# Six bunches of one-hots moved from VectorE to ScalarE, and tile 0's turning moved, in a DLRM tower kernel

### What is the reference?

```python
e = jnp.stack([tbl_0[ids[:, 0]], ..., tbl_26[ids[:, 26]]], axis=1)   # 2048 x 27 x 128
z = _L0_rec_ref(e, 27)                  # einsum('bnd,bmd->bnm'), the 351 pairs i < j
h = jnp.concatenate([z, dense_ctx], axis=1)          # 351 + 16
h = jnp.maximum(h @ W_top1 + b_top1, 0.0)            # 512
h = jnp.maximum(h @ W_top2 + b_top2, 0.0)            # 256
y = h @ W_top3
```

### What was edited?

ScalarE makes the bunches 3, 7, 11, 15, 19 and 23 of the one-hots (of 152 bunches) in place of VectorE: a pass for each chunk that writes the distance |row number - id|, and one pass over the bunch that writes relu(1 - distance). Tile 0's rows are turned, and copied by ScalarE, one bank ahead of every two bunches of unit 1's first ten, where it was all five banks after unit 0's seventh pick; the first `place_picked` of tile 0 come among them.

```diff
+BY_SCALAR = [3, 7, 11, 15, 19, 23]
-TURN_EARLY = 6
...
+            def one_hots(i):                                    # ScalarE
+                u, k, chunks = bunch(i)
+                n, at = len(chunks), i // BUNCHES
+                act.wait_ge(ids_loaded[at % ID_SLOTS], 16 * (at // ID_SLOTS + 1))
+                act.wait_ge(onehot_used, i - RING + 1)
+                for c, chunk in enumerate(chunks):
+                    op = nc.scalar.activation(onehot[:, i % RING, c, :], ids_of[:, at % ID_SLOTS, :], ACT.Abs,
+                                              bias=row_of[:, chunk:chunk + 1], scale=-1.0)
+                op.then_inc(distance_ready, 1)
+                act.wait_ge(distance_ready, made_by_scalar(i + 1))
+                nc.scalar.activation(onehot[:, i % RING, 0:n, :], onehot[:, i % RING, 0:n, :].bitcast(F32), ACT.Relu,
+                                     bias=1.0, scale=-1.0).then_inc(onehot_by_scalar, 1)
...
             for k in range(FIRST_PICK[1]):                      # ScalarE
                 if k + 2 < NP:
                     split_high(k + 2)
+                if BUNCHES * (k + 1) + 1 in BY_SCALAR:
+                    one_hots(BUNCHES * (k + 1) + 1)
                 copy_picks(BUNCHES)
-                if k == TURN_EARLY:
-                    for j in range(NB):
-                        copy_turned(0, j)
             act.wait_ge(weights_loaded, 16 * (PARTS + 4))
-            place_picked(0, 0)
-            place_picked(0, 1)
-            for slot in range(SLOTS):
-                copy_picks(bunches_in(0)[slot])
+            for j in range(NB):
+                copy_turned(0, j)
+                if j == 1:
+                    one_hots(BY_SCALAR[-1])
+                copy_picks(bunches_in(0)[2 * j])
+                copy_picks(bunches_in(0)[2 * j + 1])
+                if j == 2:
+                    place_picked(0, 0)
+                elif j == 3:
+                    place_picked(0, 1)
...
             def one_hots(i):                                    # VectorE
+                if i in BY_SCALAR:
+                    return
...
-                    pe.wait_ge(onehot_ready, i + 1)             # TensorE, in picks
+                    if i in BY_SCALAR:
+                        pe.wait_ge(onehot_by_scalar, made_by_scalar(i + 1))
+                    else:
+                        pe.wait_ge(onehot_ready, i + 1 - made_by_scalar(i))
...
             for k in range(FIRST_PICK[1]):                      # TensorE
                 picks(BUNCHES)
-                if k == TURN_EARLY:
-                    for j in range(NB):
-                        turn_rows(0, j)
             pe.wait_ge(weights_loaded, 16 * (PARTS + 4))
-            for slot in range(SLOTS):
-                picks(bunches_in(0)[slot])
+            for j in range(NB):
+                turn_rows(0, j)
+                picks(bunches_in(0)[2 * j])
+                picks(bunches_in(0)[2 * j + 1])
```

More of the change, by code:

```diff
@@ L41, with made_by_scalar @@
 SLOTS_BEFORE_LAST_RUN = 5
+def made_by_scalar(count):
+    return sum(1 for i in BY_SCALAR if i < count)
 def bunches_in(n):
@@ L169, in build @@
         turned_filled, turned_copied = sem("turned_filled"), sem("turned_copied")
-        onehot_ready, onehot_used = sem("onehot_ready"), sem("onehot_used")
+        onehot_ready, onehot_used, onehot_by_scalar = sem("onehot_ready"), sem("onehot_used"), sem("onehot_by_scalar")
+        distance_ready = sem("distance_ready")
         pick_copied, picked_placed = sem("pick_copied"), sem("picked_placed")
@@ L236, in load_ids @@
                 if i >= ID_SLOTS:
-                    sp.wait_ge(onehot_ready, BUNCHES * (i - ID_SLOTS + 1))
+                    done = BUNCHES * (i - ID_SLOTS + 1)
+                    sp.wait_ge(onehot_ready, done - made_by_scalar(done))
+                    if made_by_scalar(done) > made_by_scalar(done - BUNCHES):
+                        sp.wait_ge(onehot_by_scalar, made_by_scalar(done))
                 sp.dma_start(ids_of[:, i % ID_SLOTS, :],
@@ L559, in turn_pairs @@
                 if pairs_bank(n) is numbers:
-                    pe.wait_ge(onehot_ready, BUNCHES_IN_ALL)
+                    pe.wait_ge(onehot_ready, BUNCHES_IN_ALL - len(BY_SCALAR))
                 elif results_before(n) > 0:
```

### What did one profiled run look like?

How to read it: one execution, slowest core, us unless ns; L and a number is a source line. 1 busy time by engine, 2 the same in 40 slices (tenths; PEclk the granted TensorE clock), 3 DMA queues, 4 the chain that set the end, 5 groups by cost and what they waited for, 6 DMA issues and landing times.

```text
span 379.6 us, 13453 instructions
## 1 busy us (share of the span) xinstructions
PE 344.2 (91%) x6084; PEld 301.2 (79%) x6084; DVE 224.1 (59%) x195; ACT 170.8 (45%) x295; POOL 267.4 (70%) x284
## 2 busy tenths in 40 slices
PE   0766799999999999999999999999999999959947
PEld 0765688988888889888888889888888889738836
DVE  4799897966575848575565848475556756011010
ACT  3334424554543545364535445363544444624622
POOL 5777777777777777777777777777777777777300
PEclk9999999999999999999999999999999999969978
DMA  7987744333332353324332353325332332221100
GB/s 180 291 261 265 172 107 106 87 101 91 79 86 71 70 112 83 85 66 112 82 85 73 74 107 82 84 66 111 86 78 73 81 85 58 52 57 52 36 4 0
DMA packets 25453, 36.51 MB, mean 96 GB/s; under 512 B 8731, under 2 KB 19236, under 8 KB 25397
## 3 DMA queue, kind: packets, MB, share of 16 engines
q0 software_dynamic: 8960, 18.37, 19.4%
q1 hardware_dynamic: 15860, 16.13, 16.8%
q10 hardware_dynamic: 576, 1.16, 1.0%
HBM read 35.63 MB, written 0.01 MB: 94 GB/s over the span
## 4 chain that ended last, share of the span: by engine, by line
PE 86%; issue 4%; ACT 3%; DVE 2%; DMA 2%; POOL 2%; DVEq 0%; SPq 0%; ACTq 0%
PE pick L533 24%; PE pick L534 19%; PE layer L595 17%; PE dots L550 11%; PE turned L513 9%; PE pick L595 4%; POOL rows L225 2%; ACT packed L348 2%; PE layer L565 2%; DMA ids_of<-in_picked_ids 1%; DVE onehot L469 1%; DMA rows<-in_tbl,index 1%; PE numbers L565 1%; ACT pickedT L326 1%; DVE lo L478 1%
## 5 line engine op out<-in xcount | busy, mean ns | idle before, releaser
L225 POOL DMA_INDIRECT rows<-in_tbl,index x272 | 259.6, 954 | 85.4 <-issue 81.1
L469 DVE TENSOR_TENSOR onehot<-ids_of,numbers 128x1024 fp32r<-128x1024 int32 (+1 forms) x152 | 188.7, 1257 | 99.6 <-PE pick L534 94.7
L533 PE MATMUL pick<-onehot,hi 128*128 128x256 f32 x632 | 172.1, 306 | 20.0 <-DVE lo L478 10.7
L534 PE MATMUL pick<-onehot,lo 128*128 128x256 f32 x632 | 158.7, 285 | 0.0
L533 PEld LDWEIGHTS pick<-onehot,hi 128*128 128x128 f32 x632 | 121.7, 193 | 27.7 <-issue 10.0
L534 PEld LDWEIGHTS pick<-onehot,lo 128*128 128x128 f32 x632 | 122.3, 193 | 0.2
L326 ACT COPY pickedT<-pick 128x256 f32<-128x256 f32 x76 | 28.4, 374 | 77.4 <-PE pick L534 77.4
L313 ACT COPY eT<-turned 128x512 f32<-128x512 f32 (+2 forms) x80 | 49.4, 622 | 26.0 <-PE turned L513 25.1
L550 PEld LDWEIGHTS dots<-eT 128*27 128x27 f32 x4096 | 41.3, 105 | 21.3 <-issue 11.0
L550 PE MATMUL dots<-eT 128*27 128x27 f32 x4096 | 54.2, 191 | 2.8 <-issue 2.1
L513 PE MATMUL turned<-ident,rows 128*128 128x128 f32 x280 | 45.6, 281 | 3.8 <-DMA rows<-in_tbl,index 3.1
(11 more groups left out here) (30 smaller groups left out, 104.0 us busy)
## 6 DMA issues: line engine op xcount, KB each, us to landing
ids_of<-in_picked_ids SPq DMA_DIRECT2D x76, 128.0 KB
rows<-in_tbl,index POOLq DMA_INDIRECT x272
eT<-in_picked SPq DMA_DIRECT2D x4, 512.0 KB, 6.9
pickedT<-in_picked SPq DMA_DIRECT2D x2, 640.0 KB, 4.0
pickedT<-in_picked ACTq DMA_DIRECT2D x2, 512.0 KB, 5.8
pickedT<-in_picked SPq DMA_DIRECT2D x2, 512.0 KB, 7.4
w1s<-in_w SPq DMA_DIRECT2D x1, 768.0 KB
w2s<-in_w SPq DMA_DIRECT2D x1, 512.0 KB
```

The costliest lines, as they stand in the source:

```text
L225: pool.indirect_dma_start(rows[:, n % 2, a, :], None, all_tables[f], bass.IndirectOffsetOnAxis(ap=index[:, n, f:f + 1].bitcast(U32), axis= ...
L469: nc.vector.tensor_tensor(onehot[:, i % RING, 0:n, :], ids_of[:, at % ID_SLOTS, :].unsqueeze(1).to_broadcast([128, n, UNIT]), numbers[:, c ...
L533: nc.tensor.matmul(bank[:, 0:UNIT], hi[:, part], onehot[:, i % RING, c, :], start=first, stop=False)
L534: op = nc.tensor.matmul(bank[:, 0:UNIT], lo[:, part], onehot[:, i % RING, c, :], start=False, stop=last)
```

### How long did it take before?

| | |
|---|---|
| time, median of 3 runs | 383.66 us (380.88 to 384.28) |
| profiled execution: its own time | 381.36 us |
| its span on the core | 379.6 us |
| TensorE matmuls busy | 344.2 us (91%) |
| GpSimd busy | 267.4 us (70%) |
| idle time of GpSimd before its 272 gathers of `in_tbl`, and how much of it ended by "issue" | 85.4 us, 81.1 us |
| VectorE busy | 224.1 us (59%) |
| ScalarE busy | 170.8 us (45%) |
| idle time of TensorE before its turns that a gather's landing ended | 3.1 us |
| chain that ended last, largest shares | TensorE 86%, "issue" 4%, ScalarE 3% |

### What was expected?

The prediction took GpSimd's 280 gathers, 1.25 us a step, to bound the kernel: minus 5 us in the head plus 5 of waiting gave zero at the end. It expected 383 us, range 380.5 to 385.8.

### What happened to the run time?

Slower: a run takes 0.83% more time than it did.

The changed kernel took 384.67 us (median of 20 runs, 382.55 to 386.77), the kernel before 381.47 us beside it (20 runs, 379.74 to 384.28): a ratio of 1.0083, interval 1.0061 to 1.0105. The change costs about 3 us.

The account below looks back on a forecast made before the run.

Parts of the forecast that it names:

- VectorE sets the pace of the head; about 5 us are gained there: First 57 us: moving six one-hots to ScalarE frees at most 7.3 us of VectorE, about 5 us by the tiles' start.
- The head doesn't set the end; GpSimd's gathers do, and TensorE's gain becomes waiting: Gathers after 49.38 us: 244 steps of 1.25 us without pause; TensorE's gain becomes idle time at tile 14's fourth group.
- The change could reach the gathers only through tile 2's, which wait for tile 0's turning: Tile 2's gathers from 50.6 us: tile 0's new turning, starting near 41 us, stays ahead by some 10 us.
- A head slower by up to 3 us would be hidden: First 57 us: even a head up to 3 us slower would not move the kernel's end.
- Minus 5 in the head, plus 5 of waiting, zero at the end: Whole kernel: about 5 us gained in the head returns as TensorE's waiting for gathers, so the total stays unchanged.
- Slower, if the longer wait leaves the tail at the lower clock: Tail after 334.6 us: TensorE's longer wait lowers its clock for several microseconds, about 388 us; slower by over 1%: 0.07.

### Why the prediction missed

**Main cause.** The change made the kernel 0.83% slower (interval 0.61 to 1.05) because VectorE's splits of the tables (subtractions that read the table and its high part from SBUF), shifted by the change, hold up GpSimd's gathers more often. A gather that starts while a split is running ends about 0.8 us after it, and takes up to 2.0 us in place of 0.94. Of the first 36 gathers splits stretched five before, by 2.3 us in all; after the change eight, by 4.9 and 6.0 us in two traces. All 280 gathers follow each other without a pause and feed the end of the kernel, so each such stretch moves the end. From the first gather to the last of tile 1 it took 46.2 us before, and 48.8 and 50.0 us in two traces after the change. With the split's second input read from PSUM no gather is stretched (43.8 us for the same steps, and 43.9 in the kernel before with this edit), and the kernels with and without the change take 379.84 and 379.76 us.

The Trainium skill, "SBUF — State Buffer", section "Summary: rules for kernel authors", says that where a VectorE instruction has two inputs in SBUF while a GpSimd instruction reads SBUF, the second to issue blocks fully until the first finishes. A gather reads its row numbers from SBUF. The traces agree where the split is first: the gather started at 10.90, inside the split of 10.82 to 12.04, ended 0.82 us after that split; with one input moved to PSUM, a gather that started inside a split took 0.94. Where the gather is first they don't: a split that started 0.09 us into a gather of the changed kernel took its usual 1.22 us, so here the loss falls on the gathers.

The forecast of 383 us lies only 1.7 us under the measured time, but that nearness is luck: it stood on 383.66 us, the median of three runs, where 20 runs of the kernel before give 381.47. The change was forecast at zero and cost 3.2 us.

**"VectorE sets the pace of the head; about 5 us are gained there": right, with 3.9 us for the 5.** The first dot products came at 53.65 in place of 57.52. One duration beside that sum was misread: the 1.28 us taken for a split is 1.22, and 0.06 more where it starts together with a gather, the first sign of the contention that decided the case.

**"The head doesn't set the end; GpSimd's gathers do, and TensorE's gain becomes waiting": right.** TensorE's idle time before its turns of gathered rows rose from 3.1 to 6.5 us in the one trace of the changed kernel, most of it before 320 us and not at tile 14 as was said, and to 10.7 in the other. None of the gain arrived.

**"The change could reach the gathers only through tile 2's, which wait for tile 0's turning": this is the step that failed.** That path was indeed harmless: in the changed kernel tile 0's turning began at 40.60 us and tile 2's first gather only at 53.20, and with the turning moved alone the kernel took 381.96 us, ratio 1.0007, interval 0.9983 to 1.003. But the gathers were reached by another path, without any semaphore: with the one-hots alone moved to ScalarE it took 385.34 us, ratio 1.0109, interval 1.0081 to 1.0138. The warning was in the rows of the kernel before. The steady step of 1.25 us was read from gather 36 on; the 35 steps ahead of it, from 3.20 to 49.38, took 46.2 us, 1.32 each, 2.4 us more than 35 x 1.25 allows. Something in the head was already stretching gathers, and the change moves just that head.

**"A head slower by up to 3 us would be hidden": true of TensorE only.** For GpSimd there is no slack: with all stretches gone (the split's second input in PSUM) the last gather started at 351.65 in place of 356.53, 4.9 us earlier, and the time fell by 4.8 us.

**"Minus 5 in the head, plus 5 of waiting, zero at the end": the missing term** is the gathers' lateness, 2.0 us in the one trace (356.53 against 354.49) and 3.7 us in the other (358.21).

**"Slower, if the longer wait leaves the tail at the lower clock": a real effect, not the main one.** With 28 matmuls that nobody reads put into the last waits the changed kernel took 382.64 us where it took 384.37 without them, and the granted clock of 330 to 345 us was 1.00 in place of 0.71. But the kernel before stands at 0.77 there and pays most of it too, and with the split's second input in PSUM the changed kernel took 46.7 us from tile 14's fourth turning to the end, more than the 45.0 before, and was still a little faster than the kernel before (ratio 0.9957, interval 0.994 to 0.9974). How much of the 3 us is an added loss of clock isn't settled: from tile 14's fourth turning to the end the traces show 44.4 and 45.7 us after the change, 45.0 before. The intervals of the two runs just overlap (1.005 to 1.0106 and 1.0001 to 1.0059).

### What carries over to other kernels?

When an engine works through the kernel without a pause and feeds its end, look for everything that can lengthen one of its instructions, not only for the semaphores that it waits on: its mean step in the stretch that the change touches, against its step elsewhere, shows it. A change that only shifts the phase of two engines can undo an alignment that nobody wrote down. Where two such instructions can't be kept apart, the place of one operand may do it (here the split with one input in PSUM; the edit that was run changes what is computed, and one that keeps it wasn't tried).

### What did the runs show of the hardware?

- A VectorE `tensor_tensor` of 1024 or 1280 elements in each partition with both inputs in SBUF holds up the issue of an indirect DMA on GpSimd that starts during it: gathers that started 0.05 to 1.01 us into one of 1.22 us ended 0.81 to 0.83 us after it. With one input in PSUM, same size and 1.21 us, the gather keeps its 0.94 us.
- A `tensor_tensor` that starts 0.07 us or more into a gather isn't held up: it took its 1.22 us, and the gather 0.94 or 0.95.
- Where the two start within 0.03 us of each other, the gather took 0.94 or 0.95 us and the split up to 0.07 us longer. This was enough to lock VectorE's loop to a step of three gathers, 3.75 us; freed, it ran at 3.68.
- After a wait of 3.3 us TensorE's four transposes took 1.13 us and six matmuls of 256 columns 2.93 us; with the wait filled by matmuls 0.67 and 1.56 us (granted clock of 330 to 345 us 0.71 and 1.00). In the kernel before, after a wait of 2.6 us, they took 0.67 and 2.93 us.
